# Turned activations from the host and from DRAM in place of turning on TensorE

## The diff under test

The host passes x a second time, as `x_t`, with the features as rows. The attention half loads a group of `x_t` into `xt_raw` and splits it from there; `transpose_x` is gone, and the wait for the low part that stood ahead of `transpose_x1`. `x1t`, the turned result that TensorE made for the gate's logits already, is stored to a second DRAM tensor, `x1t_dram`, beside the store of x1 by tokens, which stays for the residual. The expert half loads its input from `x1t_dram` into `x1t_in` and splits it from there; `turn_x1` and `turn_tiles` are gone, with the wait of the base product for the low part and the wait for the gate at the third step.

```diff
-def turn_tiles(pe, banks, tokens, ident):
-
-    last = None
-    for c in range(DC):
-        for t in range(TT2):
-            last = pe.transpose(banks[c][:, t * P:(t + 1) * P], tokens[:, t, c * P:(c + 1) * P], ident[:, :])
-    return last
-
-
 def turn_mask_tiles(pe, banks, mask_wide, ident_bf):
 ...
-        x_in = local("x_in", [P, TT, D])
+        xt_raw = local("xt_raw", [P, DC, GT])
         x_res = local("x_res", [P, TT, D])
 ...
         x_tiles = x.rearrange("(n t p) d -> n p t d", t=TT, p=P)
+        xt_tiles = x_t.rearrange("(c p) (n t) -> n p c t", p=P, t=GT)
         x1_tiles = x1_dram.rearrange("(n t p) d -> n p t d", t=TT, p=P)
+        x1t_tiles = x1t_dram.rearrange("(c p) (n t) -> n p c t", p=P, t=GT)
 ...
-                    need(sp_, xt_done, i)
-                    sp_.dma_start(x_in[:, :, :], x_tiles[i]).then_inc(x_loaded, 16)
+                    need(sp_, xt_lo, i)
+                    sp_.dma_start(xt_raw[:, :, :], xt_tiles[i]).then_inc(x_loaded, 16)
 ...
                     sp_.dma_start(x1_tiles[i], x1_cur[:, :, :]).then_inc(x1_stored, 16)
+
+                def store_x1t(i):
+                    sp_.wait_ge(x1t_copied, i + 1)
+                    sp_.dma_start(x1t_tiles[i], x1t[:, :, :]).then_inc(keep.x1t_stored, 16)
 ...
                     store_x1(i - 1)
+                    store_x1t(i - 1)
                 for i in (NG - 2, NG - 1):
 ...
                     store_x1(i - 1)
-
-                sp_.dma_start(keep.x1_in[:, :, :], x1_dram.rearrange("(n t p) d -> n p t d", t=TT2, p=P)[0])\
-                    .then_inc(keep.x1_loaded, 16)
+                    store_x1t(i - 1)
+
+                sp_.wait_ge(keep.x1t_stored, 16 * (NG - 1))
+                sp_.dma_start(keep.x1t_in[:, :, :], x1t_dram.rearrange("(c p) (n t) -> n p c t", p=P, t=GT2)[0])\
+                    .then_inc(keep.x1t_loaded, 16)
                 store_x1(NG - 1)
+                store_x1t(NG - 1)
                 sp_.wait_ge(ffn_loaded, 16 * len(ffn_loads))
 ...
             def _(pe):
-                def transpose_x(i):
-                    pe.wait_ge(x_loaded, 16 * (i + 1))
-                    need(pe, logit_copied, i - 2)
-                    for c in range(DC):
-                        for t in range(TT):
-                            last = pe.transpose(mp[:, (c * TT + t) * P:(c * TT + t + 1) * P],
-                                                x_in[:, t, c * P:(c + 1) * P], ident[:, :])
-                    last.then_inc(xt_done, 1)
-
                 def project_q(i, g):
 ...
                     pe.wait_ge(x1_ready, i + 1)
+                    need(pe, logit_copied, i)
                     for c in range(DC):
 ...
                         head_out(i, g)
-                        if g == 1 and not last:
-                            transpose_x(i + 1)
                         if g == 2:
 ...
                                 project_k(i + 1)
-                                pe.wait_ge(xt_lo, i + 2)
                             if not first:
 ...
                 pe.wait_ge(ident_ready, 1)
-                transpose_x(0)
                 project_k(0)
 ...
-                pe.wait_ge(keep.x1_loaded, 16)
-                pe.wait_ge(q_copied, 8 * NG)
-                turn_tiles(pe, qp, keep.x1_in, ident).then_inc(keep.x1t_done, 1)
                 project_out(NG - 1, KV - 1)
 ...
                 pe.wait_ge(e_lo, 2)
+                pe.wait_ge(q_copied, 8 * NG)
                 pe.wait_ge(max_done, 8 * NG)
 ...
                 turn_mask_tiles(pe, (qp[0], po[1]), experts.first_mask_wide, keep.ident_bf).then_inc(keep.mask_done, 1)
-                pe.wait_ge(logit_copied, NG - 1)
                 transpose_x1(NG - 1)
 ...
                 def xt_hi_of(i):
-                    act.wait_ge(xt_done, i + 1)
+                    act.wait_ge(x_loaded, 16 * (i + 1))
                     need(act, q_done, 8 * i)
-                    act.activation(xt[:, HI, :, :].rearrange("p c n -> p (c n)"), mp[:, :], ACT.Copy).then_inc(xt_hi, 1)
+                    act.activation(xt[:, HI, :, :], xt_raw[:, :, :], ACT.Copy).then_inc(xt_hi, 1)
 ...
                     act.wait_ge(x1t_done, i + 1)
+                    need(act, keep.x1t_stored, 16 * i)
                     act.activation(x1t[:, :, :].rearrange("p c n -> p (c n)"), mp[:, :], ACT.Copy).then_inc(x1t_copied, 1)
 ...
                 act.wait_ge(o_done, 8 * NG)
-                act.wait_ge(keep.x1t_done, 1)
+                act.wait_ge(keep.x1t_loaded, 16)
                 for c in range(DC):
-                    act.activation(x1t_first[:, HI, c, :], qp[c][:, :], ACT.Copy).then_inc(keep.x1t_hi, 1)
+                    act.activation(x1t_first[:, HI, c, :], keep.x1t_in[:, c, :], ACT.Copy).then_inc(keep.x1t_hi, 1)
                 split_experts(experts.split_last)
 ...
                     dve.wait_ge(xt_hi, i + 1)
-                    lo_part(xt[:, LO, :, :].rearrange("p c n -> p (c n)"), mp[:, :],
-                            xt[:, HI, :, :].rearrange("p c n -> p (c n)")).then_inc(xt_lo, 1)
+                    lo_part(xt[:, LO, :, :], xt_raw[:, :, :], xt[:, HI, :, :]).then_inc(xt_lo, 1)
 ...
         mask_wide_ready, c_wide_ready = keep.mask_wide_ready, sem("c_wide_ready")
-        x1t_done, x1t_hi, x1t_lo = keep.x1t_done, keep.x1t_hi, keep.x1t_lo
+        x1t_hi, x1t_lo = keep.x1t_hi, keep.x1t_lo
         mask_done = keep.mask_done
 ...
         x1_tiles = x1_dram.rearrange("(n t p) d -> n p t d", t=TT2, p=P)
+        x1t_tiles = x1t_dram.rearrange("(c p) (n t) -> n p c t", p=P, t=GT2)
         out_tiles = out.rearrange("(n t p) d -> n p t d", t=TT2, p=P)
 ...
             def _(sp_):
-                def load_x1(n):
-                    need(sp_, x1t_done, n)
-                    sp_.dma_start(x1_in[:, :, :], x1_tiles[n]).then_inc(x1_loaded, 16)
+                def load_x1t(n):
+                    need(sp_, x1t_lo, 2 * n)
+                    sp_.dma_start(x1t_in[:, :, :], x1t_tiles[n]).then_inc(x1t_loaded, 16)
 ...
                 sp_.wait_ge(keep.x1_stored, 16 * NG)
-                load_x1(1)
+                sp_.wait_ge(keep.x1t_stored, 16 * NG)
+                load_x1t(1)
                 load_res(0)
                 with sp_.Fori(1, NG2 - 1) as n:
-                    load_x1(n + 1)
+                    load_x1t(n + 1)
                     load_res(n)
 ...
             def _(pe):
-                def turn_x1(n):
-
-                    pe.wait_ge(x1_loaded, 16 * (n + 1))
-                    turn_tiles(pe, pair[1], x1_in, ident).then_inc(x1t_done, 1)
-
                 def turn_masks(n):
 ...
-                    slot = {2: mask_copied, 3: x1t_lo, 4: c_copied}.get(j)
+                    slot = {2: mask_copied, 4: c_copied}.get(j)
                     if slot:
 ...
                         if not last:
-                            if j > 0:
+                            if j in (1, 3, HC - 2):
                                 pe.wait_ge(gate_done, 2 * u)
 ...
                                 turn_masks(n + 1)
-                            elif j == 2:
-                                turn_x1(n + 1)
                             elif j == HC - 2:
 ...
                     for c in range(DC):
-                        act.wait_ge(x1t_done, n + 1)
-                        act.activation(x1t[p][:, HI, c, :], pair[1][c][:, :], ACT.Copy).then_inc(x1t_hi, 1)
+                        act.wait_ge(x1t_loaded, 16 * (n + 1))
+                        act.activation(x1t[p][:, HI, c, :], x1t_in[:, c, :], ACT.Copy).then_inc(x1t_hi, 1)
 ...
                         dve.wait_ge(x1t_hi, 2 * n + c + 1)
-                        lo_part(x1t[p][:, LO, c, :], pair[1][c][:, :], x1t[p][:, HI, c, :]).then_inc(x1t_lo, 1)
+                        lo_part(x1t[p][:, LO, c, :], x1t_in[:, c, :], x1t[p][:, HI, c, :]).then_inc(x1t_lo, 1)
 ...
         keep.x1_cur = sbuf("x1_cur", [P, TT, D])
-        keep.x1_in = sbuf("x1_in", [P, TT2, D])
+        keep.x1t_cur = sbuf("x1t_cur", [P, DC, GT])
+        keep.x1t_in = sbuf("x1t_in", [P, DC, GT2])
         keep.turned = sbuf("turned", [P, 2, DC * GT2], F32R)
 ...
         keep.banks = [ctx.enter_context(nc.psum_tensor(f"bank{k}", [P, 512], F32)) for k in range(8)]
-        keep.ffn_loaded, keep.x1_loaded, keep.x1_stored = sem("ffn_loaded"), sem("x1_loaded2"), sem("x1_stored")
+        keep.ffn_loaded, keep.x1t_loaded = sem("ffn_loaded"), sem("x1t_loaded")
+        keep.x1_stored, keep.x1t_stored = sem("x1_stored"), sem("x1t_stored")
         keep.route, keep.order_ready = sem("route"), sem("order_ready")
-        keep.x1t_done, keep.x1t_hi, keep.x1t_lo = sem("x1t_done2"), sem("x1t_hi"), sem("x1t_lo")
+        keep.x1t_hi, keep.x1t_lo = sem("x1t_hi"), sem("x1t_lo")
         keep.z_done, keep.mask_wide_ready, keep.mask_done = sem("z_done"), sem("mask_wide_ready"), sem("mask_done")
 ...
     arrays = {
-        "x": put("L0_attn_x").reshape(B * T, D),
+        "x": put("L0_attn_x").reshape(B * T, D), "x_t": put("L0_attn_x").reshape(B * T, D).T,
```

(19 more changed lines are left out.)

## What the kernel has to compute

```python
def layer(x):                       # x: (4, 1024, 256)
    x = layernorm(x + local_attn(x, Wq, Wk, Wv, Wo))
    return layernorm(x + experts(x))

def local_attn(x):                  # 16 heads, 4 key heads, head size 128, blocks of 64 tokens
    q, k, v = x @ Wq, x @ Wk, x @ Wv
    # each block sees its own keys (causal) and those of the block before it (banded)
    attn = softmax(where(allowed, q @ kcat.T / sqrt(128), -1e30))
    return (attn @ vcat) @ Wo

def experts(x):                     # 8 experts, the best 2 of a token, rank 16, hidden 704
    topw, sel = top_k(x @ gate_w.T, 2)
    topw = softmax(topw, axis=1)    # over the tokens of a sequence
    for e in range(8):
        c = sum(where(sel == e, topw, 0))
        h = silu(x @ w_up.T + 2 * x @ up_A[e].T @ up_B[e].T) \
            * (x @ w_gate.T + 2 * x @ gate_A[e].T @ gate_B[e].T)
        mixed += c * h
        low += 2 * (c * h) @ down_A[e].T @ down_B[e].T
    return mixed @ w_down.T + low
```

## Where the time went without the edit

| | before |
|---|---|
| time, median of 3 runs | 1253.42 us (1250.83 to 1253.87) |
| span of the profiled execution | 1247.7 us |
| TensorE matmul (PE) busy | 1217.8 us, 98% |
| TensorE weight load (PEld) busy | 1119.3 us, 90% |
| VectorE (DVE) busy | 889.9 us, 71% |
| ScalarE (ACT) busy | 665.4 us, 53% |
| GpSimd (POOL) busy | 84.5 us, 7% |
| DMA, mean over the span | 28 GB/s |

### Profiler output for the unedited kernel

How to read it: one execution, slowest core, us unless ns; L and a number is a source line. 1 busy time by engine, 2 the same in 40 slices (tenths; PEclk the granted TensorE clock), 3 DMA queues, 4 the chain that set the end, 5 groups by cost and what they waited for, 6 DMA issues and landing times. The chain is left out here.

```text
span 1247.7 us, 24839 instructions
## 1 busy us (share of the span) xinstructions
PE 1217.8 (98%) x8517; PEld 1119.3 (90%) x8517; DVE 889.9 (71%) x2636; ACT 665.4 (53%) x1857; POOL 84.5 (7%) x111
## 2 busy tenths in 40 slices
PE   7999999999999999999999997999999999999996
PEld 6999999999999999999999996878787878787884
DVE  5676676676676675676676886677777778687876
ACT  5765666656656655655665764444443444344432
POOL 3000000000000000000000001101111101010000
PEclk9999999999999999999999997999998999899997
DMA  5140000000000000000000011000110101010000
GB/s 169 35 138 10 25 24 1 25 25 0 25 25 0 25 25 0 25 25 0 25 25 0 17 35 43 18 1 18 34 48 8 47 17 34 17 34 18 18 17 34
DMA packets 32954, 34.69 MB, mean 28 GB/s; under 512 B 1808, under 2 KB 30608, under 8 KB 32912
## 3 DMA queue, kind: packets, MB, share of 16 engines
q1 hardware_dynamic: 32912, 34.16, 8.6%
HBM read 25.76 MB, written 8.39 MB: 27 GB/s over the span
## 5 line engine op out<-in xcount | busy, mean ns | idle before, releaser
L615 ACT ACTIVATE attn_prob<-attn_neg_s,attn_neg_max 128x128 f32<-128x128 f32 x512 | 198.8, 390 | 117.0 <-DVE attn_neg_max L759 117.0
L83 PE MATMUL bank<-attn_xt,split_area 128*128 128x256 f32 x1920 | 245.2, 283 | 4.5 <-DVE split_area L735 3.0
L83 PEld LDWEIGHTS bank<-attn_xt,split_area 128*128 128x128 f32 x1920 | 232.5, 190 | 5.3 <-issue 5.3
L83 PE MATMUL bank<-attn_wo_sb,attn_o_sb 128*128 128x256 f32 x1536 | 194.6, 282 | 0.0
L83 PEld LDWEIGHTS bank<-attn_wo_sb,attn_o_sb 128*128 128x128 f32 x1536 | 184.6, 188 | 0.1
L1344 ACT ACTIVATE ffn_parts<-raw 128x512 fp32r<-128x512 f32 (+1 forms) x144 | 91.1, 633 | 138.0 <-DVE raw L1430 133.1
L735 DVE TENSOR_TENSOR turned<-bank,turned 128x512 fp32r<-128x512 f32 x130 | 83.8, 686 | 109.3 <-ACT turned L601 106.0
L601 ACT ACTIVATE turned<-bank 128x512 fp32r<-128x512 f32 x128 | 69.8, 595 | 139.4 <-PE bank L486 139.3
L475 PE MATMUL bank<-attn_kt,attn_q_sb 128*128 128x128 f32 x1024 | 126.6, 277 | 0.7 <-ACT attn_q_sb L623 0.7
L475 PEld LDWEIGHTS bank<-attn_kt,attn_q_sb 128*128 128x128 f32 x1024 | 120.9, 194 | 1.0 <-ACT attn_q_sb L623 0.9
L1334 ACT ACTIVATE raw<-bank 128x512 f32<-128x512 f32 (+1 forms) x96 | 57.4, 598 | 119.2 <-PE bank L83 93.4
(11 more groups left out here) (158 smaller groups left out, 1842.9 us busy)
## 6 DMA issues: line engine op xcount, KB each, us to landing
attn_x_in<-x SPq DMA_DIRECT2D x16, 256.0 KB, 2.8
attn_x_res<-x SPq DMA_DIRECT2D x16, 256.0 KB, 2.9
x_dram<-x_cur SPq DMA_DIRECT2D x16, 256.0 KB, 2.2
x_in<-x_dram SPq DMA_DIRECT2D x8, 512.0 KB, 4.2
ffn_x_res<-x_dram SPq DMA_DIRECT2D x8, 512.0 KB, 3.8
out<-ffn_summed SPq DMA_DIRECT2D x7, 512.0 KB, 3.2
raw<-wq SPq DMA_DIRECT2D x4, 512.0 KB, 8.6
raw<-wo SPq DMA_DIRECT2D x4, 512.0 KB, 3.5
```

The source lines that it names most:

```text
L83: last = eng.matmul(out, stationary(a, c), moving(b, c), start=start and m == 0, stop=stop and m == n - 1, skip_group_check=True)
L615: last = act.activation(out, src, ACT.Exp, bias=neg_max[:, n:n + 1], scale=-1.0, accum_out=row_sum[:, n:n + 1])
```

## A guess before measuring

The prediction took TensorE to bound the kernel wherever the change acts. Turnings worth 6.5 us in the attention loop and 7.0 us in the expert half sum to 13.5 us, so 1253.4 becomes about 1240 us, range 1233 to 1247.

## Measured

Change in run time: -1.5%.

| | before | after |
|---|---|---|
| time, median | 1253.61 us (1250.83 to 1253.87) | 1232.58 us (1231.78 to 1234.35) |
| ratio | | 0.9846, 95% interval 0.9832 to 0.9860 |
| span of the profiled execution | 1247.7 us | 1230.6 us |
| TensorE busy | 1217.8 us, x8517 | 1200.0 us, x8389 |

The account below looks back on a forecast made before the run.

Parts of the forecast that it names:

- The price of a turning: Attention loop and expert half: each turning removed saves 0.108 us, 6.5 us for 15 sets and 7.0 us for eight.
- The first set at the start: At the kernel's start: the first set of x counts for nothing, because weights still have to be loaded and split.
- The hand-over: Between the halves: the first turned load is issued later but should land before needed, during the last output projections.
- new wait: Where VectorE's parts for the next product come late without the turnings, a wait opens; a few us allowed.
- the term for the clock: Expert half: new waits make the granted clock fall more often; three times as long, 27 us more, would give 1267.

## Afterwards

### Why the forecast had the right direction and too small a size

The forecast was 1240 us, 13.5 us faster, with a range of 1233 to 1247 us. The kernel took 1232.58 us, 0.4 us below that range: 21.0 us faster by the medians, 19.3 us by the ratio (17.6 to 21.1 us). The main cause is what the forecast named, TensorE instructions taken out of a stream in which TensorE hardly ever waits. When as many idle turnings were put back at the same places, with all data still coming turned from DRAM, the time was 1250.57 us against 1252.60 us of the kernel before, and the gain was gone.

**The price of a turning was right.** The forecast read 0.108 us from the distance of weight loads, not 0.27 us from the listed duration. At full clock an attention group lost 0.47 us with four turnings (forecast 0.43) and an expert group 0.85 us with eight (forecast 0.87). From the first group's products of the second head's output to the last group's kept turnings, the 15 sets of the attention half gave 6.7 us (forecast 6.5). With 6.0 us for seven expert groups at 0.85 us and 0.9 us for the hand-over between the halves, that makes 13.6 us, against 13.5 us forecast. When the last hidden chunk's second product ran over all 128 rows in place of 64, no stretch at the lower clock was left in the expert loop of either kernel; they then took 1227.67 and 1213.47 us, 14.2 us apart, or 12.3 us by their ratios to the kernel before.

**The first set at the start gave nothing, as forecast.** Without the first turnings of x, TensorE waited 7.5 us for the split weights, and in the first group the products of the second head's output began at 42.74 us, against 42.71 us before.

**The hand-over went as forecast.** The forecast let the first turned load between the halves land in time. Its low part was done 2.5 us before the product that reads it, which came 0.86 us earlier behind the kept turnings than before.

**No new wait opened in a loop,** though the forecast allowed a few us for that. The groups of the attention loop and the undisturbed groups of the expert loop got shorter by the full price.

**The failed step is the term for the clock.** The forecast counted the stretches at the lower clock in the expert half only as a risk, brought by new waits, with an increase that would have given 1267 us, and put no gain into the sum. They became fewer. In the groups compared in the two profiles, expert groups averaged 58.1 us with turnings, 1.55 us above the 56.55 us of a group at full clock; after the change they averaged 56.47 us, 0.77 us above the 55.70 us of such a group. For seven groups that is an estimate of 5.4 us; over all six groups from load to load the same two profiles differ by less (57.73 against 56.62 us), since the number of low stretches varies. With the 13.6 us of the instructions it makes 19.0 us, beside 19.3 us by the ratio; what the medians show beyond it is not settled. That the surplus came through the clock is shown by the kernels with all 128 rows: with the loop's clock at 1.00 in both, the distance between them fell by 7 us, from 21.0 to 14.2 us by the medians and from 19.3 to 12.3 us by the ratios.

**What the low stretches follow.** They do not follow waits of TensorE: in the kernel before and in the changed one the clock went from 1.00 to 0.50 at the end of products that alternate between 64 and 128 rows. Over six kernels with such products, all 28 low stretches of the expert loops began at most 1.1 us after the start of a group's last 64-row product. These products stood 0.31 to 0.42 us apart, while PE was shown as busy all the time. With all 128 rows they stood 0.12 and 0.23 us apart, and the expert loop of either kernel stayed at 1.00. The Trainium skill, TensorE: Matmul & The Clock Gate, Part 4: PE-mode transpose, says that transposes do not count as busy in the way that matmuls do. No run here shows that this mattered: with four products of 0.23 us in place of the eight turnings, expert groups took 58.1 us as with turnings, and the kernel 1243.64 us. So other work of the same length at the same place brought the lower level as often as the turnings did. Whether the length or the place counts, and why 0.9 us do that, is open.

### What to carry to other kernels

Where TensorE never waits, price an instruction by the distance between neighbours in the timeline, and check at the same time whether others fill a wait: the products that fold in the low-rank output had filled one, and moving them behind the next product cost 6 us. Read the granted clock stage by stage ahead of such a change and look for what the low stretches follow, because a shorter loop can change how often they come: here they became fewer. Here the better prize lay in such a place: one slice over 128 rows in place of 64 in the last hidden chunk brought 19 us more, and with the routing weights spread by DMA as well the kernel took 1210.8 us.

### What was not expected of the hardware

Alternating 64-row and 128-row products of 256 columns started 0.31 us apart, all-128-row ones 0.12 us. Those of 512 columns went from 0.33 and 0.42 us to 0.23 us. The fuller product was the faster one.

The granted clock fell to 0.50 in stretches in which the profile shows TensorE 100% busy, as at 894 to 896 us of the kernel before. A busy share alone does not tell that the clock will hold.

A store of 32 KB in pieces of four bytes, for the routing weights, took 26.0 us from issue to landing, where the 256 KB stores of x1 took 3.0 us. It lay off the path here.
